# A graph convolution kernel on one core: when GpSimd starts its first loads, where the fold weights are cast, and where the first tanh stands

## The chip, the core and the metric

The kernel runs on one core of a Trainium2 chip. A core has a matrix engine (TensorE, PE in the profile), whose weight loads are listed apart (PEld), a vector engine (VectorE, DVE), an engine for functions of one operand (ScalarE, ACT), a general engine (GpSimd, POOL) and an engine that only issues transfers (SyncE, SP). Each takes its own list of instructions in order, and they wait for one another through semaphores. Transfers between the memory of the chip (HBM) and the core's own memory run on 16 DMA engines; SP, ACT and POOL each hand theirs to a queue of their own.

The metric is the time of one execution on the device in microseconds (us), as the median of several runs.

## What is computed

```python
sim  = tanh(adj * adj)                          # adj: 8192 x 8192, sparse, entries in [0, 1)
filt = sim * (adj > 0)
new_adj = filt with only the 350 largest of each row kept
h2   = tanh(x @ W_proj + b_proj)                # x: 8192 x 128
feat = relu(new_adj @ (h2 @ W_gcn) + b_gcn)
out  = layernorm(x + feat)
```

All is float32. The kernel never sorts: it counts how many entries of each row are positive and takes the plain product when no row has more than 350; an exact path that sorts by bisection stands behind a branch that these inputs do not take.

## The kernel before

**Two stages.** The setup computes g = tanh(x W_proj + b_proj) W_gcn for all 8192 rows and keeps it in the core (`g_sb`). The main stage streams adj once through the core and multiplies it with g.

**The setup** runs on TensorE and ScalarE in 16 steps `s` of 512 rows of x, plus 7 steps in which the pipeline drains (s = 16 to 22). In step s TensorE transposes four blocks of x (L488), multiplies group m = s - 2 with W_proj (L497) and group m = s - 7 with W_gcn (L507, into one of two buffers of `acc`). ScalarE copies the transposed x (L423), applies the tanh with bias (L432) and copies the product to `g_sb` (L437). Group m of L507 may only start when the copy of group m - 2 has been made. SP issues x in four pieces of 256 KB and three of 1 MB (L248, L251; the semaphores of the latter are `x_wide_loaded`), and behind them four constants (L255), the fold weights `fold_sb` among them.

**The main stage** has 16 groups of 512 rows of adj. Each is cut in eight chunks of 1024 columns, so there are 128 chunks `k`; two chunks make a slot of 4 MB, and a ring of three slots lies in `a_tiles`. GpSimd issues a slot as 16 transfers (L619), the first three slots at once, each later one when its place is free. A chunk goes through:
- VectorE squares it where it is positive, in one instruction (L322, for k = 0, 1, every eighth chunk and nearly the whole last group), or clips it (L324) and ScalarE squares it (L387);
- VectorE transposes it in 32 x 32 blocks into a ring of four `t_tiles` (L331, `turn`);
- ScalarE applies tanh in place (L409, `filter`);
- TensorE multiplies it with g in eight matmuls, listed as 16 (L531, `multiply`).

Beside this TensorE folds each slot with the bf16 weights `fold_bf` (L520, `fold_slot`, before the multiply of the slot's first chunk), and ScalarE turns the fold into a count (L404). At the end of a group ReLU, a transposition back, the sum with x and the layernorm follow on ScalarE, TensorE, VectorE and GpSimd.

**Order.** It is written out by hand for each engine. On VectorE it is: cast of `fold_sb` to `fold_bf` behind a wait for all four constants (L287, L288), square 0, turn 0, square 1, clip 2, turn 1, clip 3, turn 2, clip 4, turn 3 and so on. On ScalarE it is: the whole setup, tanh 0, tanh 1, square 2, the count of slot 0, square 3, tanh 2, square 4, tanh 3 and so on. On TensorE: the whole setup, a wait for all 16 copies to `g_sb`, fold 0, multiply 0, multiply 1, fold 1 and so on; at the first change of groups one place is skipped, and fold 4 (which waits for square 9 on ScalarE) follows multiply 6.

Of the kernel before, what the change touches and what calls it, by code (L numbers as in the profile page):

```python
# [23 lines left out]
A_RING = 3  # L24
# [3 lines left out]
ON_VECTOR = 8  # L28
PRE_BEHIND, G_BEHIND = 2, 7
HEAD = 2  # L30
LEAD = 2
STEP_BITS = 30


def build(nc, x, adj, w_proj, b_proj, w_gcn, b_gcn, eye, same_row, same_fold, fold, out):
# [15 lines left out]
    with ctx:  # L51
        def sb(name, shape, dt=F32):
            return ctx.enter_context(nc.sbuf_tensor(name, shape, dt))

        def sem(name):
            return ctx.enter_context(nc.semaphore(name))
# [13 lines left out]
        fold_sb = sb("fold_sb", [D, FOLDS])  # L70
        fold_bf = sb("fold_bf", [D, FOLDS], BF16)
# [30 lines left out]
        consts_loaded = sem("consts_loaded")  # L102
        x_first_loaded = [sem(f"x_first_loaded{q}") for q in range(4)]
        x_wide_loaded = [sem(f"x_wide_loaded{w}") for w in range(1, WIDES)]
# [18 lines left out]
        fold_ready = sem("fold_ready")  # L123
# [37 lines left out]
        def a_chunk(k):  # L161

            low = k % 2 * QUARTER
            return a_tiles[:, k // 2 % A_RING, :, low:low + QUARTER]

        on_vector = [k % ON_VECTOR == 0 or k < HEAD or LAST <= k < ALL - 1 for k in range(ALL)]

# [4 lines left out]
        def wait_squared(engine, k):  # L172

            engine.wait_ge(squared_v if on_vector[k] else squared_s, squares_of_kind(k))
# [109 lines left out]
        @block.vector  # L284
        def _(dve):
            V = nc.vector
            dve.wait_ge(consts_loaded, 64)  # L287
            V.tensor_copy(fold_bf[:, :], fold_sb[:, :]).then_inc(fold_ready, 1)  # L288

            def finish(g):  # L290

                dve.wait_ge(feat_turned, g + 2)
                dve.wait_ge(x_loaded, 16 * (g + 1))
                if g >= 1:
                    dve.wait_ge(o_ready, g)
                V.tensor_tensor(y_sb[:, :], acc[:, g % 2, :], x_sb[:, :], ALU.add).then_inc(y_ready, 1)  # L296
                dve.wait_ge(y_ready, g + 3)
                if g >= 1:
                    dve.wait_ge(mv_ready, g)
                for t in range(TILES):  # L300
                    V.bn_stats(stats[:, t, :], y_sb[:, t * D:(t + 1) * D]).then_inc(stats_ready, 1)  # L301
                moments(stats_ready, (TILES + 4) * g + TILES, TILES, mv_ready)
# [15 lines left out]
            def square(k):  # L318
                a = a_chunk(k)
                dve.wait_ge(a_loaded[k // 2 % A_RING], 256 * (k // 2 // A_RING + 1))  # L320
                if on_vector[k]:
                    V.scalar_tensor_tensor(a, a, 0.0, a, ALU.max, ALU.mult).then_inc(squared_v, 1)  # L322
                else:
                    V.tensor_scalar(a, a, 0.0, None, ALU.max).then_inc(cut_ready, 1)  # L324

            def turn(k):
                wait_squared(dve, k)
                dve.wait_ge(used, k + 1)
                if k == T_RING - 1:
                    dve.wait_ge(g_ready, X_STEPS)  # L330
                V.transpose(t_tiles[:, k % T_RING, :].rearrange("p (b i r) -> p i b r", i=STRIPS, r=32),  # L331
                            a_chunk(k).rearrange("p i (b r) -> p i b r", r=32)).then_inc(turned, 1)

            dve.sem_inc(y_ready, 2)
            for k in range(ALL):
                g, c = divmod(k, CHUNKS)
                square(k)
                if k < HEAD - 1:
                    turn(k)
                elif k >= HEAD:  # L340
                    turn(k - 1)
                if c == FINISH_AT and 1 <= g < GROUPS - 1:
                    finish(g - 1)
# [33 lines left out]
        def _(act):  # L377
# [11 lines left out]
            def count_last_group(k):  # L389

                c = k - LAST
                wait_squared(act, k)
                many = STRIPS // TILES
                for t in range(TILES):
                    if c * TILES + t >= 2:
                        act.wait_ge(a_counted, c * TILES + t - 1)
                    S.activation(junk[:, t % 2], a_chunk(k)[:, t * many:(t + 1) * many, :], ACT.Sign,  # L397
                                 accum_out=a_count[:, c, t:t + 1]).then_inc(a_counted, 1)
# [7 lines left out]
            def filter(k):  # L406
                act.wait_ge(turned, k + 1)
                t = t_tiles[:, k % T_RING, :]
                S.activation(t, t, ACT.Tanh).then_inc(filtered, 1)  # L409
# [8 lines left out]
            for s in range(X_STEPS + G_BEHIND):  # L418
# [16 lines left out]
                if m >= 0:  # L435
                    act.wait_ge(g_ready, m + 1)
                    S.activation(g_flat[:, m * GROUP:(m + 1) * GROUP], acc[:, m % 2, :], ACT.Copy).then_inc(g_copied, 1)  # L437
            for k in range(HEAD):
                filter(k)
            act.wait_ge(consts_loaded, 64)  # L440

            for k in range(ALL):
# [3 lines left out]
                if LAST <= k < ALL - 1:  # L446
                    count_last_group(k)
                if k > HEAD:
                    filter(k - 1)
# [23 lines left out]
        def _(pe):  # L473
# [69 lines left out]
            for k in range(ALL):  # L543
# [5 lines left out]
                elif k > CHUNKS:  # L549
                    multiply(k - LEAD)  # L550
                if c == TURN_AT and g >= 1:
                    turn_back(g - 1)
            for k in range(ALL - LEAD, ALL):
                multiply(k)
# [31 lines left out]
        @block.gpsimd  # L586
        def _(pool):
            G = nc.gpsimd
            G.memset(minus_half[:, :], -0.5).then_inc(half_set, 1)
            pool.wait_ge(half_set, 1)  # L590

            def normalise(g):
                y = y_sb[:, :].rearrange("p (t d) -> p t d", t=TILES)
                o = o_sb[:, :].rearrange("p (t d) -> p t d", t=TILES)
                if g >= 1:
                    pool.wait_ge(o_ready, g)
                    pool.wait_ge(o_stored, 16 * g)
                pool.wait_ge(mv_ready, g + 1)
                G.tensor_tensor(o, y, mean[:, :].unsqueeze(2).broadcast_to([D, TILES, D]), ALU.subtract)\  # L599
                    .then_inc(norm_step, 1)  # L600
                G.tensor_tensor(rstd[:, :], var_eps[:, :], minus_half[:, :], ALU.pow).then_inc(norm_step, 1)  # L601
                pool.wait_ge(norm_step, 2 * g + 2)
                G.tensor_tensor(o, o, rstd[:, :].unsqueeze(2).broadcast_to([D, TILES, D]), ALU.mult).then_inc(o_ready, 1)  # L603

            def load_wide(n):

                g, w = divmod(n, WIDES)
                strips = adj[(GROUPS - 1 - g) * GROUP:(GROUPS - g) * GROUP, :].rearrange("(i c) n -> c i n", c=32)
                if n >= A_RING:
                    done = n - A_RING + 1  # L610
                    if done <= COUNTS:
                        pool.wait_ge(folded, done)
                    else:
                        pool.wait_ge(a_counted, 2 * TILES * (done - COUNTS))
                    pool.wait_ge(turned, 2 * done)
                for j in range(4):
                    for q in (0, 2, 1, 3):
                        at = w * WIDE + q * RUN
                        pool.dma_start(a_tiles[32 * q + j:32 * q + 32:4, n % A_RING, :, :],  # L619
                                       strips[j::4, :, at:at + RUN]).then_inc(a_loaded[n % A_RING], 16)  # L620

            for n in range(ALL_WIDE):
                load_wide(n)
                g, w = divmod(n, WIDES)
                if w == 1 and g >= 2:
                    normalise(g - 2)
            normalise(GROUPS - 2)
            pool.wait_ge(o_ready, GROUPS - 1)
            pool.wait_ge(mv_ready, GROUPS)
            G.tensor_tensor(rstd[:, :], var_eps[:, :], minus_half[:, :], ALU.pow).then_inc(norm_step, 1)  # L630
            pool.wait_ge(o_stored, 16 * GROUPS)

            pool.wait_ge(flag_ready, 1)
            over = pool.value_load(over_i[0:1, 0:1])
            with pool.If(over > 0):
                pool.sem_inc(e_out, 1)
                with pool.Fori(0, ROW_TILES) as t:
                    pool.wait_ge(e_mv, t + 1)
                    G.tensor_tensor(o_sb[:, 0:D], y_sb[:, 0:D], mean[:, 0:1].broadcast_to([D, D]),
                                    ALU.subtract).then_inc(e_pool, 1)  # L640
                    G.tensor_tensor(rstd[:, 0:1], var_eps[:, 0:1], minus_half[:, 0:1], ALU.pow).then_inc(e_pool, 1)
                    pool.wait_ge(e_pool, 2 * t + 2)
                    G.tensor_tensor(o_sb[:, 0:D], o_sb[:, 0:D], rstd[:, 0:1].broadcast_to([D, D]), ALU.mult)\
                        .then_inc(e_out, 1)
# [25 lines left out]
```

## Time and profile before

| | us |
|---|---|
| median of 3 runs (1032.69 to 1036.63) | 1033.19 |
| the execution that was profiled | 1033.72 |
| its span, first to last instruction | 1031.9 |
| PE busy in it | 1004.2 |
| ACT busy | 929.1 |
| DVE busy | 928.5 |
| POOL busy | 808.7 |

The difference of 1.8 us between execution and span is what lies around the instructions. TensorE is busy nearly all of the span, but in the first 57 us its work is the setup and waits, and VectorE does nothing before 35 us. The profile lists, besides busy time, the chain of work that ended last (each piece is followed back to what released it), the instructions in order of time, and the load of the DMA queues in any stretch.

### The profile page before, as it was taken

What the parts mean: (1) busy time and instruction counts of PE and PEld (TensorE: products, weight loads), DVE (VectorE), ACT (ScalarE), POOL (GpSimd) and SP (SyncE); (2) the same over time, 40 slices, a digit from 0 to 9 for tenths busy, and PEclk for the clock granted to TensorE, in tenths of its full rate; (3) what the DMA queues carried; (4) which work ended last, traced back from release to release, by engine and by line L of the source; (5) the groups of instructions that cost most, each with busy time, mean ns of one, the idle gap of its engine ahead of it and who ended that gap; (6) DMA issues with size and microseconds to landing.
All of it is one profiled execution on the core that took longest, in us unless ns stands there. A gap on an engine that the chain in (4) does not pass through costs nothing.

```text
span 1031.9 us, 9103 instructions
## 1 busy us (share of the span) xinstructions
PE 1004.2 (97%) x3301; PEld 443.1 (43%) x3301; DVE 928.5 (90%) x458; ACT 929.1 (90%) x482; POOL 808.7 (78%) x1075
## 2 busy tenths in 40 slices
PE   5989999999999999999999999999999999999995
PEld 3744444444444444444444444444444444444442
DVE  0679999899999989999998999999899999989992
ACT  3799998989899898989989898998989899899993
POOL 9148988898898889989887987888798788878301
PEclk8999999999999999999999999999999999999998
DMA  9969888979888898989889897988889798888601
GB/s 283 342 214 309 285 296 274 319 255 310 299 285 298 272 311 264 315 275 308 280 286 304 265 324 255 316 274 290 294 269 319 258 316 275 286 297 291 207 1 32
DMA packets 169247, 282.57 MB, mean 274 GB/s; under 512 B 83056, under 2 KB 102128, under 8 KB 169200
## 3 DMA queue, kind: packets, MB, share of 16 engines
q0 software_dynamic: 147456, 269.03, 78.3%
q1 hardware_dynamic: 21168, 12.73, 4.2%
q8 instruction: 28, 0.46, 0.2%
q10 hardware_dynamic: 576, 0.20, 0.1%
q14 instruction: 19, 0.16, 0.0%
HBM read 277.17 MB, written 4.19 MB: 273 GB/s over the span
## 4 chain that ended last, share of the span: by engine, by line
PE 90%; DVE 5%; issue 2%; DMA 2%; ACT 1%; SPq 0%; POOL 0%; POOLq 0%
PE acc L531 80%; PE work L520 6%; DVE t_tiles L331 2%; DVE a_tiles L322 2%; DMA g_sb<-in_x 2%; PE acc L507 1%; PE work L497 1%; ACT t_tiles L409 1%; PE acc L539 1%; PE work L488 1%; DVE a_tiles L324 0%; SPq L248 0%; DVE stats L301 0%; DVE y_sb L296 0%; DVE o_sb L361 0%
## 5 line engine op out<-in xcount | busy, mean ns | idle before, releaser
L531 PE MATMUL acc<-t_tiles,g_sb 128*128 128x512 f32 x2048 | 897.5, 596 | 4.0 <-ACT t_tiles L409 3.9
L619 POOL DMA_DIRECT2D a_tiles<-in_adj x1024 | 747.7, 739 | 163.8 <-DVE t_tiles L331 100.6
L331 DVE STREAM_TRANSPOSE t_tiles<-a_tiles 128x4096 f32<-128x4096 f32 x128 | 568.1, 4438 | 43.7 <-ACT a_tiles L387 43.6
L531 PEld LDWEIGHTS acc<-t_tiles,g_sb 128*128 128x128 f32 x2048 | 384.4, 190 | 493.7 <-issue 484.5
L409 ACT ACTIVATE t_tiles<-t_tiles 128x4096 f32<-128x4096 f32 x128 | 461.5, 3606 | 58.6 <-DVE t_tiles L331 58.0
L387 ACT ACTIVATE a_tiles<-a_tiles 128x4096 f32<-128x4096 f32 x105 | 378.6, 3606 | 0.0
L324 DVE TENSOR_SCALAR a_tiles<-a_tiles 128x4096 f32<-128x4096 f32 x105 | 237.1, 2258 | 1.0 <-DMA a_tiles<-in_adj 0.8
L322 DVE SCALAR_TENSOR_TENSOR a_tiles<-a_tiles 128x4096 f32<-128x4096 f32 x23 | 100.8, 4384 | 0.0
L520 PE MATMUL work<-a_tiles,fold_bf 128*32 128x512 bf16 x960 | 65.4, 391 | 1.3 <-issue 1.3
L599 POOL TENSOR_TENSOR o_sb<-y_sb,mean 128x512 f32<-128x512 f32 x15 | 29.2, 1944 | 39.1 <-DVE var_eps L316 38.8
L520 PEld LDWEIGHTS work<-a_tiles,fold_bf 128*32 128x32 bf16 x960 | 19.9, 94 | 52.4 <-issue 37.2
L397 ACT ACTIVATE junk<-a_tiles 128x1024 bf16<-128x1024 f32 x32 | 33.4, 1044 | 3.1 <-DVE a_tiles L322 2.9
L404 ACT ACTIVATE work<-work 128x512 f32<-128x512 f32 x60 | 34.7, 578 | 0.0
L288 DVE CAST fold_bf<-fold_sb 128x32 bf16<-128x32 f32 x1 | 0.2, 182 | 35.3 <-DMA same_fold_sb<-in_same_fold 35.3
L488 PE MATMUL work<-eye_sb,g_sb 128*128 128x128 f32 x64 | 12.7, 335 | 11.4 <-DMA g_sb<-in_x 11.4
L507 PEld LDWEIGHTS acc<-wg_sb,t_tiles 128*128 128x128 f32 x128 | 16.2, 191 | 5.4 <-issue 5.0
L432 ACT ACTIVATE t_tiles<-work,bp_sb 128x512 f32<-128x512 f32 x16 | 11.0, 689 | 8.0 <-PE work L497 5.6
L488 PEld LDWEIGHTS work<-eye_sb,g_sb 128*128 128x128 f32 x64 | 9.5, 174 | 17.5 <-DMA g_sb<-in_x 10.4
L603 POOL TENSOR_TENSOR o_sb<-o_sb,rstd 128x512 f32<-128x512 f32 x15 | 15.6, 1040 | 1.2
L507 PE MATMUL acc<-wg_sb,t_tiles 128*128 128x128 f32 x128 | 16.3, 276 | 0.0
L601 POOL TENSOR_TENSOR rstd<-var_eps,minus_half 128x4 f32<-128x4 f32 x15 | 15.5, 1033 | 0.0
L414 ACT ACTIVATE feat<-acc,bg_sb 128x512 f32<-128x512 f32 x16 | 10.7, 668 | 5.3 <-PE acc L531 5.3
(45 smaller groups left out, 128.3 us busy)
## 6 DMA issues: line engine op xcount, KB each, us to landing
a_tiles<-in_adj POOLq DMA_DIRECT2D x1024, 256.0 KB, 4.8
x_sb<-in_x SPq DMA_DIRECT2D x16, 256.0 KB, 3.0
out_dram<-o_sb SPq DMA_DIRECT2D x16, 256.0 KB, 3.1
g_sb<-in_x SPq DMA_DIRECT2D x4, 256.0 KB, 5.6
eye_sb<-in_eye ACTq DMA_DIRECT2D x1, 64.0 KB, 3.0
wp_sb<-in_L_gnn_W_proj ACTq DMA_DIRECT2D x1, 64.0 KB, 3.9
wg_sb<-in_L_gnn_W_gcn ACTq DMA_DIRECT2D x1, 64.0 KB, 7.4
same_row_sb<-in_same_row SPq DMA_DIRECT2D x1, 64.0 KB, 8.2
```

The costliest lines, as they stand in the source:

```text
L322: V.scalar_tensor_tensor(a, a, 0.0, a, ALU.max, ALU.mult).then_inc(squared_v, 1)
L324: V.tensor_scalar(a, a, 0.0, None, ALU.max).then_inc(cut_ready, 1)
L331: V.transpose(t_tiles[:, k % T_RING, :].rearrange("p (b i r) -> p i b r", i=STRIPS, r=32), a_chunk(k).rearrange("p i (b r) -> p i b r", r= ...
L387: S.activation(a_chunk(k), a_chunk(k), ACT.Square).then_inc(squared_s, 1)
L397: S.activation(junk[:, t % 2], a_chunk(k)[:, t * many:(t + 1) * many, :], ACT.Sign, accum_out=a_count[:, c, t:t + 1]).then_inc(a_counted, 1)
L404: S.activation(sums, sums, ACT.Sign, accum_out=f_count[:, n:n + 1]).then_inc(f_counted, 1)
L409: S.activation(t, t, ACT.Tanh).then_inc(filtered, 1)
L488: ins = T.transpose(work[:, s % 3, t * D:(t + 1) * D], x_all[:, w, q * TILES + t, :], eye_sb[:, :])
L507: ins = T.matmul(acc[:, m % 2, b * D:(b + 1) * D], rows, wg_sb[:, :], start=True, stop=True)
L520: ins = T.matmul(work[32 * w:32 * w + 32, n % 4, :], fold_bf[:, :], upper[:, i, :, 1], start=(i < 4), stop=(i >= STRIPS - 4))
L531: ins = T.matmul(acc[:, g % 2, :], g_sb[:, c, b, :], t_tiles[:, k % T_RING, b * GROUP:(b + 1) * GROUP], start=(c == 0 and b == 0), stop=(c ...
L619: pool.dma_start(a_tiles[32 * q + j:32 * q + 32:4, n % A_RING, :, :], strips[j::4, :, at:at + RUN]).then_inc(a_loaded[n % A_RING], 16)
```

## The change

1. GpSimd waits for the second of the 1 MB pieces of x (three quarters of x are then there) before it issues slot 0, and for the last piece before it issues slot 1. Before, it waited for neither.
2. VectorE casts the fold weights, with the wait for the constants, between turn 0 and square 1 instead of ahead of everything.
3. ScalarE applies tanh 0 inside the setup, in step 19 behind the copy of group 12 to `g_sb`, instead of behind the last copy.

```diff
+FIRST_TANH = 19
...
-            dve.wait_ge(consts_loaded, 64)
-            V.tensor_copy(fold_bf[:, :], fold_sb[:, :]).then_inc(fold_ready, 1)
...
                 if k < HEAD - 1:
                     turn(k)
+                    dve.wait_ge(consts_loaded, 64)
+                    V.tensor_copy(fold_bf[:, :], fold_sb[:, :]).then_inc(fold_ready, 1)
                 elif k >= HEAD:
...
                     S.activation(g_flat[:, m * GROUP:(m + 1) * GROUP], acc[:, m % 2, :], ACT.Copy).then_inc(g_copied, 1)
-            for k in range(HEAD):
+                if s == FIRST_TANH:
+                    filter(0)
+            for k in range(1, HEAD):
                 filter(k)
...
-                if n >= A_RING:
+                if n < 2:
+                    pool.wait_ge(x_wide_loaded[n + 1], 16)
+                elif n >= A_RING:
```

GpSimd's list from its first load of adj on, before; each row is one transfer or several alike, with the semaphores it waits for:

```order
L619 DMA a_tiles<-in_adj 8x16x512 [waits half_set]
L619 DMA a_tiles<-in_adj 8x16x512 x47
L619 DMA a_tiles<-in_adj 8x16x512 [waits turned,folded]
L619 DMA a_tiles<-in_adj 8x16x512 x15
L619 DMA a_tiles<-in_adj 8x16x512 [waits turned,folded]
```

The same place after the change, where `x_wide_loaded2` and `x_wide_loaded3` are the second and the third 1 MB piece of x:

```order
L623 DMA a_tiles<-in_adj 8x16x512 [waits x_wide_loaded2,half_set]
L623 DMA a_tiles<-in_adj 8x16x512 x15
L623 DMA a_tiles<-in_adj 8x16x512 [waits x_wide_loaded3]
L623 DMA a_tiles<-in_adj 8x16x512 x31
L623 DMA a_tiles<-in_adj 8x16x512 [waits turned,folded]
L623 DMA a_tiles<-in_adj 8x16x512 x15
```

The first 16 transfers and the 32 behind them each have a wait ahead of them now; the fourth slot's wait is as it was.

VectorE's list from its start, before (`a_loaded0` is the landing of slot 0, `a_loaded1` that of slot 1, `consts_loaded` that of the four constants):

```order
L288 CAST fold_bf<-fold_sb 128x32 [waits consts_loaded]
L322 SCALAR_TENSOR_TENSOR a_tiles<-a_tiles 128x16x256 [waits a_loaded0]
L331 STREAM_TRANSPOSE t_tiles<-a_tiles 128x16x8x32 [waits used,squared_v]
L322 SCALAR_TENSOR_TENSOR a_tiles<-a_tiles 128x16x256 [waits a_loaded0]
L324 TENSOR_SCALAR a_tiles<-a_tiles 128x16x256 [waits a_loaded1]
L331 STREAM_TRANSPOSE t_tiles<-a_tiles 128x16x8x32 [waits used,squared_v]
```

And after the change:

```order
L320 SCALAR_TENSOR_TENSOR a_tiles<-a_tiles 128x16x256 [waits a_loaded0]
L329 STREAM_TRANSPOSE t_tiles<-a_tiles 128x16x8x32 [waits used,squared_v]
L339 CAST fold_bf<-fold_sb 128x32 [waits consts_loaded]
L320 SCALAR_TENSOR_TENSOR a_tiles<-a_tiles 128x16x256 [waits a_loaded0]
L322 TENSOR_SCALAR a_tiles<-a_tiles 128x16x256 [waits a_loaded1]
L329 STREAM_TRANSPOSE t_tiles<-a_tiles 128x16x8x32 [waits used,squared_v]
```

The cast and its wait stand two places later, and square 0 waits for slot 0 alone.

ScalarE's list where the setup ends and the main stage begins, as a difference:

```order
 L432 ACTIVATE t_tiles<-work,bp_sb 128x16x32 [waits g_ready,pre_ready]
-L437 ACTIVATE g_sb<-acc 128x512 [waits g_ready] x6
-L409 ACTIVATE t_tiles<-t_tiles 128x4096 [waits turned] x2
+L437 ACTIVATE g_sb<-acc 128x512 [waits g_ready] x3
+L409 ACTIVATE t_tiles<-t_tiles 128x4096 [waits turned]
+L437 ACTIVATE g_sb<-acc 128x512 [waits g_ready] x3
+L409 ACTIVATE t_tiles<-t_tiles 128x4096 [waits turned]
 L387 ACTIVATE a_tiles<-a_tiles 128x16x256 [waits cut_ready,consts_loaded]
```

One of the two tanh has moved ahead of the last three copies to `g_sb`.

## Rows read from the trace of the kernel before

**Rows 1.** The page, part 4: share of the span by engine on the chain.

```profile
PE 90%; DVE 5%; issue 2%; DMA 2%; ACT 1%; SPq 0%; POOL 0%; POOLq 0%
```

**Rows 2.** The chain in order of time, 0 to 130 us: start, duration, engine and line.

```profile
18.62 1.12 PE work L488 x4
...
21.44 0.85 PE work L488 x4
...
24.00 0.55 PE work L488 x4
...
25.41 0.44 PE work L488 x4
...
47.72 5.62 PE acc L507 x48
...
53.96 3.52 ACT t_tiles L409
...
57.52 15.70 PE acc L531 x32
...
111.20 0.57 issue
111.77 1.11 PE work L520 x11
```

**Rows 3.** The same chain at the last group, from 860 us on.

```profile
910.93 13.93 PE acc L531 x32
...
925.34 0.70 DVE y_sb L296
```

**Rows 4.** VectorE's instructions by time: start, duration, line, count, idle before and releaser.

```profile
35.29 0.18 DVE L288 CAST fold_bf<-fold_sb 128x32 bf16<-128x32 f32 x1 [35.29 <-DMA same_fold_sb<-in_same_fold]
35.42 4.43 DVE L322 SCALAR_TENSOR_TENSOR a_tiles<-a_tiles 128x4096 f32<-128x4096 f32 x1
...
50.75 4.44 DVE L331 STREAM_TRANSPOSE t_tiles<-a_tiles 128x4096 f32<-128x4096 f32 x1
...
64.50 4.45 DVE L331 STREAM_TRANSPOSE t_tiles<-a_tiles 128x4096 f32<-128x4096 f32 x1 [7.15 <-ACT a_tiles L387]
...
99.47 4.43 DVE L331 STREAM_TRANSPOSE t_tiles<-a_tiles 128x4096 f32<-128x4096 f32 x1
```

**Rows 5.** ScalarE's instructions by time, same columns, 48 to 112 us.

```profile
50.56 0.60 ACT L437 ACTIVATE g_sb<-acc 128x512 f32<-128x512 f32 x1 [0.42 <-PE acc L507]
...
53.85 7.11 ACT L409 ACTIVATE t_tiles<-t_tiles 128x4096 f32<-128x4096 f32 x2
60.87 3.60 ACT L387 ACTIVATE a_tiles<-a_tiles 128x4096 f32<-128x4096 f32 x1
...
103.94 3.62 ACT L409 ACTIVATE t_tiles<-t_tiles 128x4096 f32<-128x4096 f32 x1 [2.05 <-DVE t_tiles L331]
...
108.07 3.61 ACT L387 ACTIVATE a_tiles<-a_tiles 128x4096 f32<-128x4096 f32 x1
```

**Rows 6.** DMA queues, 0 to 30 us (q1 SP, q0 POOL, q10 ACT): packets, MB, share.

```profile
q1 hardware_dynamic: 3758, 4.18, 47.1%
q0 software_dynamic: 2318, 4.25, 46.6%
q10 hardware_dynamic: 576, 0.20, 2.6%
```

**Rows 7.** DMA queues in the one microsecond from 3 to 4 us.

```profile
q1 hardware_dynamic: 576, 0.29, 95.4%
q10 hardware_dynamic: 123, 0.06, 19.1%
```

**Rows 8.** GpSimd's issue of slot 3, by time: start, duration, idle before.

```profile
55.81 10.50 POOL L619 DMA_DIRECT2D a_tiles<-in_adj  x16 [25.97 <-DVE t_tiles L331]
```

**Rows 9.** Two stretches: engines' busy time, then PE clock, DMA share, GB/s.

```profile
58.00:60.00 2.00, 2.00 (x4) 0.87 (x3) 0.00 (x0) 2.00 (x1) 2.00 (x5) 0.56 0.63 162
...
70.00:72.00 2.00, 2.00 (x6) 0.95 (x5) 2.00 (x2) 2.00 (x1) 0.00 (x0) 1.00 0.51 179
```

## The prediction

> **What bounds the kernel now.** I read the chain of work first, since it tells which engine's time is the time of the kernel. TensorE holds 90% of it [rows 1]. In order of time the chain has three parts. Up to 53.96 us it is the setup on TensorE, paced by x until 18.62 and by TensorE from there; then comes tanh 0 on ScalarE, and from 57.52 on the multiplies [rows 2]. They run until 925, where VectorE's sum for group 14 follows TensorE's last matmul of that stretch [rows 3]; the last group's work follows from there. So whatever brings the start of the multiplies forward moves everything behind it, if the other engines keep up.
>
> Whether they do is read next, from VectorE and ScalarE between 35 and 112 us. VectorE idles to 35.29 because the fold weights' cast stands first in its list and waits for the last constant; square 0 follows at 35.42, and turn 1 ends at 50.75 + 4.44 = 55.19 [rows 4]. ScalarE does tanh 0 and 1 from 53.85 on, then square 2 from 60.87 [rows 5]. VectorE waits 7.15 us for that square, begins turn 2 at 64.50 and has no gap from there to the end of turn 7 at 99.47 + 4.43 = 103.9 (11 instructions, the first and the last shown) [rows 4]. For turn 7 ScalarE idles 2.05 us, does tanh 7, a count and square 9 (108.07 to 111.68) [rows 5], and for square 9 TensorE waits 0.57 us, from 111.20 to fold 4 at 111.77 [rows 2]. **This is the place to watch**: the first group is governed by two paths, TensorE's own and that from square 2 over VectorE, and they meet at fold 4 with 0.57 us between them. The gain is the smaller of what the two gain.
>
> **Edit 1, x ahead of adj.** Before, x and the first slots share the 16 DMA engines: by 30 us SP's queue had moved 4.18 MB (all of x) and GpSimd's 4.25 MB (slot 0 is 16 x 0.262 = 4.19 MB) [rows 6]. Without adj, x runs at the rate of the microsecond from 3 to 4: 576 packets of 512 bytes, 0.29 MB, a share of 95% [rows 7]. Three quarters of x are 6144 packets, 10.7 us; the rate held from 3.0 us at the latest, so they are through by 13.7 and GpSimd goes on at about 14.0.
>
> When does slot 0 land then? The row nearest to it is slot 3, which had the DMA engines to itself: issue begins at 55.81 [rows 8], the stretch 58 to 60 has a DMA share of 0.63 (so packets began near 58.7, 2.9 us after the issue), and in 70 to 72 another 179 GB/s x 2 us = 0.36 MB passed, about 1.1 us at 340 GB/s, so the slot was through at 71.1 [rows 9]. That is 15.3 us from the first issue. In the new kernel the last quarter of x (2048 packets, 3.6 us) ends at 17.3 and covers nearly all of the 2.9 us; for the overlap and the constants I add 1.0. Slot 0 lands at 14.0 + 15.3 + 1.0 = 30.3. The bytes say the same: x, weights and slot 0 were moved by 30 us in the other order, too [rows 6]. So the first edit brings x forward and costs slot 0 nothing.
>
> The Trainium skill (DMA: Bandwidth & Descriptors, Specifications) gives about 1 us to the first byte of a transfer issued by GpSimd. The 2.9 us of rows 8 and 9 do not agree; by the page slot 0 would land near 28.4 (an estimate), and I go by the rows.
>
> **TensorE's path.** Setup step 2 needs the weights of ScalarE's queue: 576 packets [rows 6] at 123 per us [rows 7], 4.7 us, so at about 8.0 with the start near 3. Its projection ends at 9.7, and step 3 begins. The trace has two paces for a step: 2.82 and 2.56 us at 18.62 and 21.44, where work began after a pause, and 1.41 from 24.00 to 25.41 [rows 2]. At the slow pace throughout, step 6 begins at 9.7 + 3 x 2.7 = 17.8, at the fast one at 9.7 + 3 x 1.41 = 13.9; it began at 24.00, so TensorE is 6.2 to 10.1 us earlier. I take 8.0, near the middle, since before, too, two steps were slow before the pace changed. From step 6 on x is there (the last piece lands near 17.5), and the setup runs as before.
>
> **Edit 3, tanh 0 in the setup.** The copy of group 12 (the fourth last) ended at 50.56 + 0.60 = 51.16 [rows 5], now at 43.2. Turn 0 is done 4.4 + 4.5 us after slot 0's landing, at 39.2, so ScalarE does not wait; 4.0 us of cover, and each us that turn 0 is later than 43.2 costs a us there. Queued behind tanh 0 are the copies 13 to 15, and TensorE waits for them: half of 7.11 [rows 5] to 46.7, copy 13 to 47.3, the product of group 15 (5.62 / 6 [rows 2]) to 48.3, its copy to 48.9, fold 0 (1.1) to 50.0. Multiply 0 starts at 50.0 where it started at 57.52: 7.5 us. Without edit 3 the copies would end at 46.0, tanh 0 at 49.5 and multiply 0 would start there, with fold 0 under the tanh. So the edit costs TensorE 0.5 us, and saves ScalarE nothing, because tanh 1 waits for turn 1 either way (below). I count it as nothing, from 0 to 0.5 us of loss, hidden by the other path. TensorE idles some 3 us beside tanh 0; before, it idled at 55 to 57.5 and then had a granted clock of 0.56 from 58 to 60 [rows 9], that is mostly the lower level. I take the same loss again, so multiply 0 and 1 take 15.7 us as before [rows 2]. TensorE would reach fold 4 at 111.20 - 7.5 = 103.7, 8.1 us ahead of 111.77.
>
> **VectorE's path, edit 2.** Square 0 begins at 30.3, 5.1 us earlier. The cast now stands behind turn 0 at 39.2; the constants are issued behind x in SP's queue and land near 20, and even as late as before (35.29) nobody would wait. It takes 0.18 us, 0.1 of it in sequence, and only moves. With edit 1 the constants are early anyway, so edit 2 alone is worth some 0.1 us. Slot 1 lands 4.19 MB / 0.342 = 12.3 us after slot 0, at 42.6; clip 2 asks for it at 43.8. Turn 1 ends 55.19 - 35.42 + 0.1 = 19.9 us after 30.3, at 50.2. ScalarE is free at 48.9 and waits for it; tanh 1 ends at 53.7 and square 2 begins there, where it began at 60.87. That is 7.2 us, and from there the path to fold 4 is as before. Slot 2 lands at 55; clip 4 asks for it after turn 2, at 61.7. Slot 3 waits for turn 1 and fold 0, both earlier.
>
> **The sum.** The smaller of 8.1 (TensorE) and 7.2 (VectorE) is 7.2 us. Behind fold 4 all engines are ahead by the same, and the chain is TensorE's to the last group [rows 3], so nothing gives it back. The profiled execution took 1033.72 us; 1033.72 - 7.2 = 1026.5. It stands 0.53 above the median of the runs, so the forecast is **1026.0 us**.
>
> **Rivals.**
> - *x is no faster alone (the change does not do what it says).* If SP's queue paces itself, x keeps its 30 us [rows 6] and three quarters land near 23. Slot 0 lands at 39; tanh 0, in ScalarE's list ahead of three copies, holds the setup until turn 0 at 48, square 2 begins at 62.5, and the kernel is **slower by 1.6: 1034.8**. It decides from a landing of slot 0 at 37.5. For it: x had only about half of the engines up to 30 us. Against it: 95% of them in rows 7. Chance 0.05; 0.03 of it for so late a slot 0 (past 42.7) that it costs over 0.5%.
> - *TensorE binds.* With the slow pace up to step 6 its gain is 6.3, and with weights at 10 us instead of 8 it is 4.3: 1026.9 to **1028.9**. Chance 0.15.
> - *Slot 1 is late.* If it needs the 15.3 us of a slot on its own instead of 12.3 behind slot 0, it lands at 45.6, clip 2 and turn 1 are 1.8 late, and 5.4 is left: **1027.8**. Chance 0.12.
> - *GpSimd's packets start at once.* Then slot 0 lands 2.9 earlier, VectorE gains 10.1 and TensorE's 8.1 binds: **1025.1**. Chance 0.05. The skill's page named above would go this way.
>
> **How the numbers follow.** The forecast has 0.63. A measurement of this kernel can tell some 0.5% (5.2 us) from no change, so "faster" means below 1028.0: the forecast, the last rival, most of TensorE's and of slot 1's, 0.80. "The same" takes the rest of these and of the first rival, 0.17, and "slower" 0.03. The range leaves out the ends: 1024.2 (9 us, both paths better than summed) to 1030.0 (3.2 us, late weights or a slot 0 at 34).
>
> **What would show it.** In the profile after: GpSimd's first issue at 14; L488 without waits for x behind 13 us; square 0 at 30.3 and released by the DMA, not by a constant; tanh 0 near 43 with no wait for turn 0; tanh 1 released by turn 1 near 50; fold 4 near 104.6 with TensorE waiting up to 1 us. A first issue past 20, or ScalarE waiting for turn 0 inside the setup, would make the prediction wrong.

## The result, and the profile after

| | before | after |
|---|---|---|
| median in the same measurement, us | 1035.45 (7 runs, 1032.69 to 1036.79) | 1029.0 (7 runs, 1028.59 to 1031.2) |
| ratio, 95% interval | | 0.995, 0.9933 to 0.9967 |
| profiled execution, us | 1033.72 | 1029.0 |
| its span, us | 1031.9 | 1027.2 |

The change makes the kernel faster by half a per cent, 5.2 us of 1033 (3.4 to 6.9 by the interval). The three runs shown ahead of the prediction had 1033.19, and further runs of the kernel before, beside the experiments, have medians from 1033.13 to 1033.29. The forecast was 1026.0 with a gain of 7.2 us: the direction is right and 1029.0 lies in the range, but 7.2 us lies just outside the interval, and the two spans differ by 4.7 us. The prediction also put 0.80 on a time below 1028.0; 1029.0 fell above that line, in the part given 0.17. So 2.5 us of the forecast gain are missing, and this part looks for them.

From the page of the kernel after, busy time by engine (part 1) and the shares of the chain (part 4, answering to [rows 1]):

```profile
PE 1002.7 (98%) x3301; PEld 442.8 (43%) x3301; DVE 928.4 (90%) x458; ACT 928.8 (90%) x482; POOL 809.9 (79%) x1075
...
PE 85%; DVE 7%; issue 3%; DMA 2%; ACT 1%; POOL 1%; SPq 0%; POOLq 0%
```

No engine's work has changed. But TensorE has lost 5 points of the chain, and VectorE has gained 2. Where, the chain of the kernel after shows in order of time (start, duration, engine and line; answers to [rows 2, 3]):

```profile
4.32 11.01 DMA g_sb<-in_x
...
15.37 0.70 issue
16.07 0.81 POOL a_tiles L623
16.88 0.00 issue
16.88 8.26 POOL a_tiles L623 x14
25.14 7.57 DMA a_tiles<-in_adj
...
32.73 4.44 DVE a_tiles L320
...
48.15 4.45 DVE t_tiles L329
...
56.14 3.61 ACT a_tiles L387
...
67.93 14.15 PE acc L533 x32
...
105.11 1.92 issue
107.03 1.10 PE work L522 x16
108.13 13.93 PE acc L533 x32
...
906.18 13.93 PE acc L533 x32
```

Before, the chain ran through the setup on TensorE up to 53.96. Now it leaves TensorE altogether until 67.93: three quarters of x, then GpSimd's issue, slot 0's landing at 32.7, VectorE's first squares and transpositions, tanh 1, square 2, turn 2 and tanh 2. Behind fold 4 the two kernels are alike: the multiplies after it began at 112.89 before and begin at 108.13 now, 4.76 earlier, and the same multiplies at the last group went from 910.93 [rows 3] to 906.18, 4.75 earlier. The span is the start of the multiplies after fold 4 plus 919.0, in both kernels (1031.9 - 112.89 and 1027.2 - 108.13) and, within 0.1, in the experiments from e1_wait_only to e8_half_x_turn_first. So the question is only what sets fold 4.

VectorE by time, after (start, duration, line, shape, idle before and releaser; answers to [rows 4]):

```profile
32.73 4.43 DVE L320 SCALAR_TENSOR_TENSOR a_tiles<-a_tiles 128x4096 f32<-128x4096 f32 x1 [32.73 <-DMA a_tiles<-in_adj]
...
41.56 0.14 DVE L339 CAST fold_bf<-fold_sb 128x32 bf16<-128x32 f32 x1
...
48.15 4.44 DVE L329 STREAM_TRANSPOSE t_tiles<-a_tiles 128x4096 f32<-128x4096 f32 x1
...
59.77 4.45 DVE L329 STREAM_TRANSPOSE t_tiles<-a_tiles 128x4096 f32<-128x4096 f32 x1 [5.01 <-ACT a_tiles L387]
```

And ScalarE, same columns (answers to [rows 5]):

```profile
41.91 3.61 ACT L409 ACTIVATE t_tiles<-t_tiles 128x4096 f32<-128x4096 f32 x1
...
52.62 3.62 ACT L409 ACTIVATE t_tiles<-t_tiles 128x4096 f32<-128x4096 f32 x1 [3.79 <-DVE t_tiles L329]
56.14 3.60 ACT L387 ACTIVATE a_tiles<-a_tiles 128x4096 f32<-128x4096 f32 x1
...
103.33 3.60 ACT L387 ACTIVATE a_tiles<-a_tiles 128x4096 f32<-128x4096 f32 x1
```

Square 0 is now released by the DMA, the cast waits for nobody, and turn 1 ends 19.9 us after square 0's start (32.73 to 52.6), as forecast. Tanh 1 waits 3.79 us for it, and square 2 starts at 56.14 instead of 60.87: 4.73 us, which is the whole gain of the span. The last row is square 9: it ends at 106.93 and fold 4 starts at 107.03, so the 1.92 us that the chain calls "issue" are TensorE's wait for it. Every row of this path is as forecast but the first: slot 0 landed at 32.73, not 30.3.

### The profile page after: what moved, and what is told of

The parts are those of the page before. It is cut to its first block, busy times and chain, and to the rows that moved or that the text cites. A ratio compares the mean times of both kernels' runs of the same rounds, so it can differ in the third digit from the quotient of the medians.

```text
span 1027.2 us, 9104 instructions
## 1 busy us (share of the span) xinstructions
PE 1002.7 (98%) x3301; PEld 442.8 (43%) x3301; DVE 928.4 (90%) x458; ACT 928.8 (90%) x482; POOL 809.9 (79%) x1075
## 3 DMA queue, kind: packets, MB, share of 16 engines
HBM read 277.17 MB, written 4.19 MB: 274 GB/s over the span
## 4 chain that ended last, share of the span: by engine, by line
PE 85%; DVE 7%; issue 3%; DMA 2%; ACT 1%; POOL 1%; SPq 0%; POOLq 0%
PE acc L533 79%; PE work L522 6%; DVE t_tiles L329 4%; DVE a_tiles L320 3%; DMA g_sb<-in_x 1%; POOL a_tiles L623 1%; DMA a_tiles<-in_adj 1%; ACT t_tiles L409 1%; PE acc L541 1%; ACT a_tiles L387 0%; DVE a_tiles L322 0%; SPq L249 0%; DVE stats L299 0%; DVE y_sb L294 0%; SPq L252 0%
## 5 line engine op out<-in xcount | busy, mean ns | idle before, releaser
L320 DVE SCALAR_TENSOR_TENSOR a_tiles<-a_tiles 128x4096 f32<-128x4096 f32 x23 | 100.9, 4385 | 32.7 <-DMA a_tiles<-in_adj 32.7
L299 DVE BATCH_NORM_STATS2 stats<-y_sb 128x6 f32<-128x128 f32 x64 | 14.0, 281 | 0.5
L294 DVE TENSOR_TENSOR y_sb<-acc,x_sb 128x512 f32<-128x512 f32 x16 | 10.8, 672 | 3.1 <-PE acc L541 3.1
```

## The experiments

The theory: slot 0's landing sets VectorE's path, that path sets fold 4, and each us of landing is a us of span. The rivals: TensorE, whose own path lost time at the tanh in the setup; ScalarE, which holds fold 4 whatever comes first; and that the single profiled execution differs by chance. "Landing" below is the start of square 0 where the DMA releases it.

| kernel | landing | fold 4 | span | median (runs) | ratio to before, 95% |
|---|---|---|---|---|---|
| after | 32.73 | 107.03 | 1027.2 | 1029.0 (7) | 0.995, 0.9933 to 0.9967 |
| e1_wait_only | 32.06 | 106.29 | 1026.5 | 1029.02 (5) | 0.9948, 0.993 to 0.9966 |
| e2_cast_only | 31.69 | 109.81 | 1030.0 | 1033.55 (10) | 1.0, 0.9987 to 1.0012 |
| e3_tanh_only | cast first | 110.36 | 1030.5 | 1033.81 (10) | 0.9996, 0.9982 to 1.001 |
| e4_no_tanh_in_setup | 32.41 | 107.60 | 1027.8 | 1029.4 (4) | 0.9951, 0.9932 to 0.997 |
| e5_whole_x | 36.16 | 110.48 | 1030.7 | 1032.34 (10) | 0.9989, 0.9974 to 1.0004 |
| e6_half_x | 32.26 | 106.58 | 1026.8 | 1028.55 (5) | 0.9958, 0.9944 to 0.9972 |
| e7_turn_first | 32.05 | 104.27 | 1024.4 | 1026.78 (4) | 0.9941, 0.9924 to 0.9959 |
| e8_half_x_turn_first | 32.15 | 104.36 | 1024.5 | 1026.44 (4) | 0.9937, 0.992 to 0.9954 |
| e9_square2_vector | 32.34 | 103.79 | 1025.7 | 1026.9 (4) | 0.994, 0.9923 to 0.9956 |
| e10_slot1_held | 32.07 | 111.84 | 1032.0 | 1033.79 (one run) | |
| e11_turn_first_fold4_later | 32.66 | moved | 1024.7 | 1026.35 (4) | 0.9942, 0.9919 to 0.9965 |
| e12_fold4_later | 32.16 | moved | 1026.3 | 1028.39 (8) | 0.9952, 0.9935 to 0.9968 |

### One part of the change at a time

**e1_wait_only**: the kernel before with GpSimd's two waits and nothing else.

```diff
-                if n >= A_RING:
+                if n < 2:
+                    pool.wait_ge(x_wide_loaded[n + 1], 16)
+                elif n >= A_RING:
```

> Edit 1 alone on the kernel before. Slot theory (the landing of slot 0 sets the end through square 0, turn 1, tanh 1 and square 2 up to fold 4; edits 2 and 3 add nothing): square 0 near 32.8 us, square 2 on ScalarE near 56.2, fold 4 near 107, span 1027.2 within 0.4, as with all three edits. Rival (the edits add up, each takes its own wait away): one to four us of the 4.7 are missing, span 1028 to 1031.

It has the whole gain: 0.9948, the after's ratio. The constants, behind x in SP's queue, are early too: the cast ran at 19.05 instead of 35.29, so square 0 waits for slot 0 alone, and this one edit shortens both paths, the setup's and VectorE's. TensorE waits only 0.37 us at fold 4 here and 2.88 us at multiply 2, for tanh 2; VectorE's path is the same in length (994.4 us from the landing to the end, 994.5 in after).

**e2_cast_only**: the kernel before with the cast behind turn 0.

```diff
-            dve.wait_ge(consts_loaded, 64)
-            V.tensor_copy(fold_bf[:, :], fold_sb[:, :]).then_inc(fold_ready, 1)
...
                     turn(k)
+                    dve.wait_ge(consts_loaded, 64)
+                    V.tensor_copy(fold_bf[:, :], fold_sb[:, :]).then_inc(fold_ready, 1)
```

> Edit 2 alone on the kernel before. Slot theory: VectorE starts near 30 instead of 35.4, but the setup still ends at 54, tanh 0 and 1 follow it, square 2 stays at 60.9 and the span at 1031.9 within 0.4. Rival (VectorE's late start is what the kernel pays for): the span falls by the 5 us that VectorE starts earlier, to 1027.

VectorE by time:

```profile
31.69 4.42 DVE L319 SCALAR_TENSOR_TENSOR a_tiles<-a_tiles 128x4096 f32<-128x4096 f32 x1 [31.69 <-DMA a_tiles<-in_adj]
```

and ScalarE in the same execution:

```profile
51.90 7.11 ACT L408 ACTIVATE t_tiles<-t_tiles 128x4096 f32<-128x4096 f32 x2
58.92 3.60 ACT L386 ACTIVATE a_tiles<-a_tiles 128x4096 f32<-128x4096 f32 x1
```

VectorE starts 3.7 us earlier than before, and ten runs show no difference: 1.0. ScalarE does tanh 0, tanh 1 and square 2 without a gap right behind its setup, so an earlier square 0 meets nobody who waits for it. Before, then, it was the setup that held square 2, and e1_wait_only, which brings x forward and with it the constants, says that x held the setup: an early VectorE alone is worth nothing, with an early x it is worth the whole gain. The span of this one execution is shorter (1030.0), but its setup happened to be early: step 6 began at 22.00, against 23.79 in the profiled execution of before, on an edit that touches neither x nor TensorE. Against the ten runs it says nothing.

The row shows a second thing. Without any wait, with x and adj sharing the DMA engines, slot 0 is there at 31.69. The prediction had taken "by 30 us" from the bytes.

**e3_tanh_only**: the kernel before with tanh 0 in step 19 of the setup.

```diff
+                if s == 19:
+                    filter(0)
-            for k in range(HEAD):
+            for k in range(1, HEAD):
```

> Edit 3 alone on the kernel before. Slot theory: tanh 0 moves to 51.1, the last copy to 56.5, tanh 1 ends near 60 (0.9 earlier), multiply 0 starts at 58 (0.5 later), and at fold 4 TensorE's own path leaves 0.1 us of gain at most: span 1031.4 to 1032.2. Rival (taking 3.6 us of tanh off the end of the setup counts in full or in half): span 1028.3 to 1030.

Nothing that the runs can tell: 0.9996, 0.9982 to 1.001. The shorter span of its profiled execution, 1030.5, is again an early setup: step 6 began at 21.47, 2.3 us earlier than before, and of this fold 4 kept 1.4.

**e4_no_tanh_in_setup**: the kernel after without that edit.

```diff
-                if s == FIRST_TANH:
-                    filter(0)
-            for k in range(1, HEAD):
+            for k in range(HEAD):
```

> The changed kernel without edit 3 (tanh 0 behind the setup again). Slot theory: tanh 1 waits for turn 1 near 52.6 either way, so square 2, fold 4 and the span stay, 1027.2 within 0.4; multiply 0 starts up to 1 us earlier and then waits at multiply 2. Rival (tanh 0 in the setup is what lets the multiplies start early): 1 to 3.6 us longer.

The runs can't tell it from after (0.9951 and 0.995). In the trace it loses some 0.9 us: after's span less its landing is 994.5, which gives 1026.9 for a landing at 32.41, and it took 1027.8. TensorE by time:

```profile
67.60 17.03 PE L531 MATMUL acc<-t_tiles,g_sb 128*128 128x512 f32 x32 [2.88 <-ACT t_tiles L409]
```

and the stretch behind it (busy time of PE, PEld, DVE, ACT and POOL, then the granted PE clock as a share of the full one, DMA share, GB/s):

```profile
68.00:70.00 2.00, 2.00 (x3) 0.77 (x3) 2.00 (x1) 2.00 (x1) 0.00 (x0) 0.50 0.18 70
```

TensorE waited 2.88 us for tanh 2, then had the lower level of its clock (0.50), and multiplies 2 and 3 took 17.03 us in the chain where after's took 14.15. It reaches fold 4 at 107.60 without a wait: here TensorE binds, by little. So in the traces the third edit is worth 0 (e1_wait_only is without it and loses nothing) to 0.9 us, here through the clock and not through ScalarE. e1_wait_only, without the tanh in the setup too, has the same wait of 2.88 us. From multiply 2 to the wait at fold 4 it took 38.74 us (67.18 to 105.92), after 37.18 (67.93 to 105.11) and e4_no_tanh_in_setup 40.0. So how much the wait costs differs between executions, and VectorE's path hides the first 1.9 us of it.

### When slot 0 lands

**e5_whole_x**: slot 0, too, waits for the last piece of x.

```diff
-                    pool.wait_ge(x_wide_loaded[n + 1], 16)
+                    pool.wait_ge(x_wide_loaded[2], 16)
```

> The changed kernel, but slot 0 waits for the last piece of x too. Slot theory: the issue starts near 19.3 instead of 16.1, slot 0 lands about 2.6 us later (less of x beside it), and fold 4 and the span are later by the same, span 1029.8 within 0.6. Rival (TensorE's setup sets the end, and slot 0 has time): span stays at 1027.2, since TensorE has x as early as before.

GpSimd by time, and VectorE's first instruction:

```profile
18.85 28.52 POOL L623 DMA_DIRECT2D a_tiles<-in_adj  x48 [17.99 <-DMA g_sb<-in_x]
...
36.16 4.43 DVE L320 SCALAR_TENSOR_TENSOR a_tiles<-a_tiles 128x4096 f32<-128x4096 f32 x1 [36.16 <-DMA a_tiles<-in_adj]
```

The landing is 3.43 us later than after's, fold 4 3.45, the span 3.5. That is one to one, as the theory has it, and it spends most of the gain: 0.9989. I had expected 2.6 us, because less of x would move beside the slot. That relief did not come: slot 0 took 17.31 us from its first issue, with no x beside it, and 16.66 in after. ScalarE waited 4.34 us for turn 0 inside the setup, and this cost nothing on top.

**e6_half_x**: slot 0 waits for half of x, slot 1 for three quarters, slot 2 for all.

```diff
-                if n < 2:
-                    pool.wait_ge(x_wide_loaded[n + 1], 16)
+                if n < 3:
+                    pool.wait_ge(x_wide_loaded[n], 16)
```

> The changed kernel, each slot waiting for one piece of x less: slot 0 for half of x, slot 1 for three quarters, slot 2 for all. Slot theory: the issue starts near 12, the third and fourth quarter of x share the DMA engines with it, slot 0 lands near 30.7, two us earlier, and span is 1025.2 within 0.8, as TensorE still finds x in time (step 8 asks at 18). Rival (bytes moved set the landing, and x beside it takes back all): slot 0 lands near 32.5 and the span stays.

GpSimd and VectorE by time:

```profile
11.79 28.42 POOL L623 DMA_DIRECT2D a_tiles<-in_adj  x48 [10.93 <-DMA g_sb<-in_x]
...
32.26 4.43 DVE L320 SCALAR_TENSOR_TENSOR a_tiles<-a_tiles 128x4096 f32<-128x4096 f32 x1 [32.26 <-DMA a_tiles<-in_adj]
```

The issue begins 4.28 us earlier, the landing comes 0.47 earlier, and the span is 0.4 shorter. My expectation that an earlier issue brings the landing near 30.7 fell. x and slot 0 share the DMA engines, and what both need together sets the landing, nearly in whichever order they come: half of x, three quarters, or no wait at all (e2_cast_only) gave 32.15 and 32.26, 32.05 to 32.73, and 31.69. Waiting for all of x is the limit of this: in e5_whole_x the DMA engines had a share of 0.01 and 0.00 from 18 to 20 us, between x and the slot, and the landing was 36.16.

From the landing to the end after, e1_wait_only, e5_whole_x and e6_half_x took 994.4 to 994.5 us. Four executions agree within 0.1, so what separates these spans is the landing, not chance.

**e10_slot1_held**: slot 1 is issued only when slot 0 has landed, which leaves slot 0 alone behind x.

```diff
-                if n < 2:
-                    pool.wait_ge(x_wide_loaded[n + 1], 16)
+                if n == 0:
+                    pool.wait_ge(x_wide_loaded[1], 16)
+                elif n == 1:
+                    pool.wait_ge(x_wide_loaded[2], 16)
+                    pool.wait_ge(a_loaded[0], 256)
```

> The changed kernel, slot 1 issued only when slot 0 has landed. It asks why slot 0 landed 16.6 us after its issue began and 2.4 later than forecast. If the packets of slot 1 behind it hold its last packets up, slot 0 lands near 31. If a slot's last packets come late by themselves (one DMA engine behind the others), it lands at 32 to 33 as before. Slot 1 is then 3 to 4 us late either way, clip 2 waits for it and the span is 1 to 3 us longer than the changed kernel's.

The last microseconds ahead of slot 0's landing (columns as above):

```profile
29.00:30.00 1.00, 1.00 (x5) 0.52 (x5) 0.00 (x0) 0.79 (x3) 0.00 (x0) 1.00 0.91 308
30.00:31.00 1.00, 1.00 (x11) 1.00 (x10) 0.00 (x0) 0.80 (x2) 0.00 (x0) 1.00 0.41 156
31.00:32.00 1.00, 1.00 (x6) 0.52 (x5) 0.00 (x0) 0.96 (x2) 0.00 (x0) 1.00 0.11 41
```

Slot 0 landed at 32.07, in the one run, as with slot 1 behind it (32.05 to 32.73), so slot 1's packets do not delay it. The rows show why bytes misled: at 30 us the DMA engines begin to fall idle, and what is left of the slot moves at a share of 0.41 and then 0.11. Its last packet moved between 31.6 and 31.8, and square 0 started within 0.5 us of it. Slot 1 then came late:

```profile
50.62 2.42 DVE L322 TENSOR_SCALAR a_tiles<-a_tiles 128x4096 f32<-128x4096 f32 x1 [5.25 <-DMA a_tiles<-in_adj]
```

Turn 1 began at 52.97 instead of 48.15, and the span was 1032.0: 4.8 us for 4.8. I had expected 1 to 3.

### The path behind the landing

**e7_turn_first**: on VectorE, turn 1 ahead of clip 2.

```diff
-                if k < HEAD - 1:
+                if k < HEAD:
                     turn(k)
-                    dve.wait_ge(consts_loaded, 64)
-                    V.tensor_copy(fold_bf[:, :], fold_sb[:, :]).then_inc(fold_ready, 1)
-                elif k >= HEAD:
+                    if k == 0:
+                        dve.wait_ge(consts_loaded, 64)
+                        V.tensor_copy(fold_bf[:, :], fold_sb[:, :]).then_inc(fold_ready, 1)
+                elif k > HEAD:
                     turn(k - 1)
```

> The changed kernel with VectorE's turn 1 ahead of clip 2 instead of behind it; nothing else. Slot theory: turn 1 ends 2.2 us earlier, tanh 1 and square 2 follow it, and fold 4 and the span fall by 2.2, to 1025.0 within 0.5. Rival (TensorE's path is the bound): no change, 1027.2, or at most the 1 us that TensorE waited at multiply 2.

ScalarE by time, then TensorE's fold 4:

```profile
49.85 3.62 ACT L410 ACTIVATE t_tiles<-t_tiles 128x4096 f32<-128x4096 f32 x1 [2.77 <-DVE t_tiles L329]
53.38 3.60 ACT L388 ACTIVATE a_tiles<-a_tiles 128x4096 f32<-128x4096 f32 x1
...
104.27 1.11 PE L523 MATMUL work<-a_tiles,fold_bf 128*32 128x512 bf16 x16 [1.88 <-issue]
```

Clip 2 takes 2.2 us, and tanh 1 starts that much earlier. From landing to the end the kernel takes 1024.4 - 32.05 = 992.35 us, after's took 994.5: 2.15 us for an exchange that adds no work. Together with e5_whole_x this shows that the path on VectorE binds, since the lists of TensorE and ScalarE are unchanged. It is also the better kernel: the median is 1026.78, and three of its four runs lie below all seven of after.

**e8_half_x_turn_first** joins e6_half_x and e7_turn_first.

> Half of x ahead of slot 0 and turn 1 ahead of clip 2, together. Slot theory: VectorE's path gains 4 us or more over the changed kernel, and TensorE's own path, which had 3.0 us left at fold 4 (1.1 at multiply 2, 1.9 at fold 4), becomes the bound: span 1024.2 within 0.6, with no wait of TensorE for ScalarE at multiply 2. Rival: the gains add in full, 1023 or less, which would mean that TensorE was not that near.

992.35 us from the landing, as in e7_turn_first, and a landing at 32.15: half of x adds nothing. The span came out as expected and the reason did not: VectorE's path gained 2.7 us up to fold 4 and not 4, and TensorE, without a wait at multiply 2, still waited 1.34 us at fold 4. So TensorE is not the bound here.

**e9_square2_vector**: e7_turn_first, and VectorE does square 2 itself.

```diff
-        on_vector = [k % ON_VECTOR == 0 or k < HEAD or LAST <= k < ALL - 1 for k in range(ALL)]
+        on_vector = [k % ON_VECTOR == 0 or k <= HEAD or LAST <= k < ALL - 1 for k in range(ALL)]
```

> Turn 1 ahead of clip 2 as in e7_turn_first, and square 2 on VectorE (4.4 us) instead of a clip there (2.25) and a square on ScalarE. Slot theory: VectorE's wait of 2.8 us for ScalarE's square 2 goes and 2.15 us of work come, so turn 2 and fold 4 are 0.6 earlier than there, span near 1023.8 if slot 0 lands at 32.0; VectorE then has no gap from the landing of slot 0 on. Rival (ScalarE's load is what holds the first group): taking a square of 3.6 us from it is worth 2 us, span 1022.5 with TensorE as the bound.

Its chain at fold 4, and two microseconds of the multiplies after it:

```profile
101.88 1.92 issue
103.79 1.09 PE work L523 x15
104.88 15.63 PE acc L534 x32
```

```profile
106.00:108.00 2.00, 2.00 (x3) 0.75 (x3) 2.00 (x1) 2.00 (x2) 2.00 (x4) 0.50 0.92 293
```

Fold 4 comes 0.48 us earlier than in e7_turn_first, 0.77 counted from the landing, where 0.6 was expected and the rival wanted 2. But the multiplies after it ran at the lower level and took 15.63 us instead of 13.93. The wait ahead of fold 4 is 1.92 us in this kernel and in after; the same stretch of after, from 106 to 108, was granted the full clock:

```profile
106.00:108.00 2.00, 0.97 (x16) 0.39 (x16) 2.00 (x2) 2.00 (x2) 2.00 (x1) 1.00 1.03 363
```

So 0.48 us were won and 1.7 lost to the clock, in this execution; the timed ratio, 0.994, is that of e7_turn_first within its interval.

**e11_turn_first_fold4_later** and **e12_fold4_later** take the waiting fold out of TensorE's way: multiply 7 stands ahead of fold 4, in e7_turn_first and in after.

```diff
+                if k == CHUNKS + 1:
+                    multiply(k - LEAD)
...
-                elif k > CHUNKS:
+                elif k > CHUNKS + 1:
```

> As e7_turn_first, and on TensorE multiply 7 ahead of fold 4, so that it does not wait for square 9 with a finished tanh 7 in front of it. Slot theory: the 1.9 us of wait at fold 4 go, multiply 7 starts at 102.4 plus what slot 0 lands later than 32.05, and everything behind is 1.9 earlier: span 1022.5 within 0.6. Rival (ScalarE and VectorE are behind by then, so the wait comes back at multiply 8 or at a later slot): no change from 1024.4.

> The changed kernel with multiply 7 ahead of fold 4 alone. Slot theory: as there, 1.9 us of wait at fold 4 go, span 1025.3 within 0.6 if slot 0 lands at 32.7; TensorE's wait for tanh 2 before multiply 2 (1.1 us) stays. Rival: no change from 1027.2, the wait comes back behind.

The wait is gone at fold 4 and back at fold 5, 1.59 us in both kernels. TensorE in e11_turn_first_fold4_later:

```profile
119.52 1.08 PE L523 MATMUL work<-a_tiles,fold_bf 128*32 128x512 bf16 x16 [1.59 <-ACT a_tiles L388]
```

From the landing to the end it takes 992.0 us (e7_turn_first 992.35) and 994.1 (after 994.5): 0.3 to 0.4 us, no more. The rival is right here: TensorE does not get ahead of the squares on ScalarE in the first two groups, and moving the fold only moves where that is seen.

## Why the prediction was right in kind and too large

**The step that failed is slot 0's landing**, "14.0 + 15.3 + 1.0 = 30.3". It was 32.73, 2.4 us later, and since the path behind it ran as forecast the gain fell from 7.2 to 4.7. The path was right and sizes were wrong; neither of the two signs of failure that the prediction named (a first issue past 20, ScalarE waiting for turn 0 in the setup) came up. Two terms were too small.

*GpSimd goes on at 14.0.* It issued at 16.07, 2.07 us later. DMA queues of after from 0 to 13.7, from 0 to 15.3 and from 0 to 32.7 us (packets, MB, share; answers to [rows 6, 7]):

```profile
q1 hardware_dynamic: 3159, 3.14, 80.7%
...
q1 hardware_dynamic: 3393, 3.61, 83.3%
...
q0 software_dynamic: 2691, 4.95, 45.0%
```

The rate was right: three quarters of x are 3.15 MB, and SP's queue had moved 3.14 MB at 13.7, the very time that I worked out. But the wait ended at 15.35, when the queue had moved 3.61 MB, and the chain then has 0.70 us ahead of the first issue. I had allowed 0.3 us for both together. In the same way slot 0 is 4.19 MB, and GpSimd's queue had moved 4.95 MB when it landed. A queue's bytes tell what all its transfers have moved; a landing comes behind the last packet of one of them, and packets of the next piece are moved in the meantime. That it is one of the 16 DMA engines that trails is what the falling share in e10_slot1_held suggests; no run shows single engines.

*15.3 + 1.0 us from issue to landing.* It was 16.66 from the first issue, 0.36 more. Alone behind x it was 16.36 (e10_slot1_held: 15.71 to 32.07), so slot 1 is not the reason. That the sum came so near is luck, for its two parts were wrong in opposite directions. The 15.3 let slot 3 of the kernel before move at full rate to its end, at 71.1. Read by single microseconds, it did not (columns as in [rows 9]):

```profile
70.00:71.00 1.00, 1.00 (x4) 0.47 (x3) 1.00 (x1) 1.00 (x1) 0.00 (x0) 1.00 0.82 283
71.00:72.00 1.00, 1.00 (x4) 0.48 (x3) 1.00 (x2) 1.00 (x1) 0.00 (x0) 1.00 0.21 74
72.00:73.00 1.00, 1.00 (x3) 0.19 (x1) 1.00 (x1) 1.00 (x2) 0.00 (x0) 1.00 0.05 20
```

Its last packets moved after 72.5, at least 16.7 us behind the issue at 55.81: the same tail as in e10_slot1_held, in the very rows that the 15.3 came from. The 1.0 for x beside the slot, on the other hand, shows nowhere: with no x beside it the slot took 17.31 us (e5_whole_x), with the last quarter beside it 16.36 to 17.26 (eight kernels).

The check of the sum against [rows 6] failed for the first of these causes: "by 30 us" all of slot 0's bytes had been counted in GpSimd's queue, yet without any wait the slot lands at 31.69 (e2_cast_only). A check by the same kind of number is no second source. With it gone, the statement that the first edit "costs slot 0 nothing" still holds nearly (31.69 against 32.05 to 32.73).

**VectorE's path** was right in every step: 19.9 us from square 0 to the end of turn 1, tanh 1 waiting for it, square 2 3.5 us later. e5_whole_x and e7_turn_first show that this is what binds. **The cast alone is worth nothing** (e2_cast_only), as said.

**TensorE's path** gained, but not as summed. In after:

```profile
14.81 0.60 PE L490 MATMUL work<-eye_sb,g_sb 128*128 128x128 f32 x4
...
46.15 2.05 PE L509 MATMUL acc<-wg_sb,t_tiles 128*128 128x128 f32 x8 [2.86 <-ACT g_sb L437]
48.93 1.90 PE L522 MATMUL work<-a_tiles,fold_bf 128*32 128x512 bf16 x16 [0.73 <-issue]
50.76 15.06 PE L533 MATMUL acc<-t_tiles,g_sb 128*128 128x512 f32 x32
...
67.93 2.41 PE L533 MATMUL acc<-t_tiles,g_sb 128*128 128x512 f32 x5 [1.09 <-ACT t_tiles L409]
```

Step 6 of the setup began at 14.81, against 23.79 in the same list of before: 9.0 earlier instead of 8.0. Then tanh 0 in the setup left TensorE idle for 2.86 us, as reckoned, but the clock fell at once, not only at the multiplies:

```profile
46.00:48.00 2.00, 1.85 (x8) 1.78 (x8) 2.00 (x2) 0.49 (x2) 0.00 (x0) 0.52 1.05 345
```

Group 15's product took 2.05 us instead of 0.94 and fold 0 1.90 instead of 1.1. (Not in every kernel: in e7_turn_first the same 2.86 us of idling left the product at 1.13.) So multiply 0 started at 50.76, not 50.0, although the setup was 1.0 us ahead of the sum. The edit's price on this path was mis-sized too: from step 6 to multiply 0 TensorE took 35.95 us in after and 33.57 in e4_no_tanh_in_setup, 36.11 in e3_tanh_only and 33.73 before, 2.4 us more in both pairs where 0.5 was reckoned. It cost nothing, because TensorE waits 1.09 us for tanh 2 and 1.92 us at fold 4 (up to 1 had been forecast): the other path hid it. The rival "TensorE binds" is refuted for after and seen, barely, in e4_no_tanh_in_setup.

**The tanh in the setup** was put at 0 to 0.5 us of loss. The runs show none clear of noise (e3_tanh_only 0.9996, 0.9982 to 1.001), and with GpSimd's waits the trace has a gain of up to 0.9 us by the clock. Its cover was thin: turn 0 ended at 41.64, and ScalarE came to tanh 0 at 41.91, 0.3 us later where 4.0 had been forecast. That cover went with the late slot and with a setup that was early.

**The other rivals.** x did come faster, slot 1 was not late (clip 2 has no wait; it came 13.2 us behind square 0, the prediction had 13.5), and GpSimd's packets did not start at once. From 17 to 18 us, a microsecond after the first issue, its queue moved 65 packets with 0.01 MB, and from 18 to 19 it moved 0.16 MB, so the slot's data came some 2 us behind the issue. The Trainium skill (DMA: Bandwidth & Descriptors, Specifications) gives about 1 us to the first byte. What the 65 small packets carried the rows don't tell. In e5_whole_x, where nothing else was moving, the first packets came 1.4 to 1.65 us behind the first issue (18.85; none up to 20.25, 77 from there to 20.5), so the measured time is longer. The sum by the page (28.4) would have missed the landing by 4.3 us instead of 2.4.

**Nothing gave the gain back** behind fold 4, as forecast: 4.76 us at fold 4, 4.75 at the last group, 4.7 in the span.

## What to carry to other kernels

Take a transfer's landing from the instruction that waited for it; a queue's bytes and its rate gave one that was 1.65 us too early for x (13.7 against 15.35) and as much for slot 0 (30 against 31.69) and slot 3 (71.1 against 72.5 or later), and a check by bytes repeats the error. Where two paths meet with half a microsecond between them, ask of each edit which of them it shortens: the cast alone shortened one that then waited for the other. And once the binding path is known, look along it for work that nobody waits for yet: clip 2 ahead of turn 1 cost 2.15 us, nearly half of what the whole change had brought.

## What the runs showed of the hardware that I had not expected

- From the end of a semaphore's wait to GpSimd's first transfer there are 0.70 us, in after as in e1_wait_only, e5_whole_x, e6_half_x, e7_turn_first and e9_square2_vector.
- A wait of TensorE of 1.92 us is free at one time and costs 1.7 us at another: the clock after it was 1.00 in after, 0.50 in e9_square2_vector. What TensorE did right before was the same: 16 matmuls of a multiply (7.06 us in both chains). What tells the two cases apart stays open.
- GpSimd's issue of 48 transfers took 28.52 us in after, the last 12 of them beside VectorE's squares and transpositions, and 28.42 us before, when it was through ahead of VectorE's first instruction at 35.29 [rows 4]: this work does not slow it. Clips seem to: the 16 transfers of slot 3, a third of that work, took 10.54 us in after and 13.92 in e7_turn_first, beside 1.6 and 6.0 us of clips. No run takes the clips away, so this is not shown.
